# A 16-head int8 attention: another order of copies, exponents and maxima, and two row operations on another engine

### Which function is being tuned?

```python
def _L2_xattn_ref(x, cond, mask, wq, bq, wk, bk, wv, bv, wo, bo):
    q = _w8a8_linear(x, wq, bq).reshape(B, N, H, D).transpose(0, 2, 1, 3)
    k = (cond @ wk.T + bk).reshape(B, L, H, D).transpose(0, 2, 1, 3)
    v = (cond @ wv.T + bv).reshape(B, L, H, D).transpose(0, 2, 1, 3)
    scores = jnp.einsum('bhnd,bhld->bhnl', q, k) * inv_sqrt_d + mask[:, None]
    attn = jax.nn.softmax(scores, axis=-1)
    o = jnp.einsum('bhnl,bhld->bhnd', attn, v)
    o = o.transpose(0, 2, 1, 3).reshape(B, N, C)
    return _w8a8_linear(o, wo, bo)
...
x = x + _L2_xattn_ref(_layernorm(x, axis=-1), ctx_2048, mask_BxSxS2_ff0, ...)
```

### What was edited?

ScalarE takes step s's copy before its exponent, not behind it. VectorE copies three units of eight (2, 4 and 6) instead of the odd ones, ScalarE the other five. VectorE takes the maximum of the first unit of a group at the end of its step, behind that step's copy and other work. GpSimd normalises the rows of sequences 1 to 3 and adds the output bias to the residual ahead of time; VectorE adds the product to that residual one step later than before, and takes the moments one step later still.

```diff
@@ -1832,6 +1832,9 @@
     return tasks
 
 
+VECTOR_COPIES = (2, 4, 6)
+
+
 def int8_attention(nc, w, resid, semaphores, shared_in):
 
     with ExitStack() as ctx:
...
@@ -1912,6 +1915,14 @@
 
             return u // U, u // H2 % TB, u % H2 // HG, u % HG
 
+        def by_vector(u):
+            return u % 8 in VECTOR_COPIES
+
+        def copies(u):
+
+            n = sum(by_vector(i) for i in range(u + 1))
+            return u + 1 - n, n
+
         def head(g, i):
             return g % NK * 2 * HG + 2 * i + g // NK
 
@@ -1949,7 +1960,10 @@
 
             def rows(b, j):
                 t = b * TB + j
-                link(nc.vector.tensor_scalar(xn[:, j, :], resid[:, t, :], mv[:, t, 0:1], rstd[:, t:t + 1], ALU.subtract, ALU.mult))
+                if b:
+                    dve.wait_ge(xn_ready, t - TB + 1)
+                else:
+                    link(nc.vector.tensor_scalar(xn[:, j, :], resid[:, t, :], mv[:, t, 0:1], rstd[:, t:t + 1], ALU.subtract, ALU.mult))
                 row_scales(xn[:, j], row["xmax"][:, t:t + 1], row["xs"][:, t:t + 1], row["xinv"][:, t:t + 1], xinv_ready)
 
             def clip_rows(b, j):
@@ -1981,7 +1995,7 @@
                 dve.wait_ge(probsT_psum, u + 1)
                 if u >= 2 * HG:
                     dve.wait_ge(av_done, u // HG - 1)
-                nc.vector.tensor_copy(probsT[:, u % (2 * HG)].rearrange("p k q -> p (k q)"), ps_t[:, u % 2]).then_inc(odd_taken, 1)
+                nc.vector.tensor_copy(probsT[:, u % (2 * HG)].rearrange("p k q -> p (k q)"), ps_t[:, u % 2]).then_inc(dve_copied, 1)
 
             def take_output(b, j):
                 t = b * TB + j
@@ -2005,10 +2019,13 @@
                 t = b * TB + j
                 dve.wait_ge(y_psum, t + 1)
                 nc.vector.scalar_tensor_tensor(y[:], ps_m[:, 0:D], row["os"][:, t:t + 1], wrow[:, 1], ALU.mult, ALU.mult).then_inc(y_taken, 1)
+
+            def add_rows(t):
                 dve.wait_ge(y_taken, t + 1)
-                link(nc.vector.tensor_tensor(y[:], y[:], bo[:], ALU.add))
-                dve.wait_ge(dve_chain, chain[0])
+                dve.wait_ge(bo_added, t + 1)
                 nc.vector.tensor_tensor(resid[:, t, :], y[:], resid[:, t, :], ALU.add).then_inc(y_added, 1)
+
+            def moments(t):
                 dve.wait_ge(y_added, t + 1)
                 take_moments(dve, t)
 
@@ -2045,12 +2062,12 @@
             take_queries(0)
             dve.wait_ge(pads_ready, 2)
             take_values(0, 1)
-            for s in range(UT + 12):
+            for s in range(UT + 14):
                 b, at = s // U, s % U
                 kind, tb, a = tasks.get(s - 1, (None, 0, 0))
-                if s < UT:
+                if s < UT and s % HG:
                     maximum(s)
-                if s >= 2 and s % 2 and s - 2 < UT:
+                if s >= 2 and s - 2 < UT and by_vector(s - 2):
                     take_probs(s - 2)
                 if kind == "v":
                     take_values(tb, a)
@@ -2060,6 +2077,10 @@
                     take_output(tb, a)
                 if kind == "y":
                     add_output(tb, a)
+                for before, step in ((2, add_rows), (3, moments)):
+                    earlier = tasks.get(s - before, (None, 0, 0))
+                    if earlier[0] == "y":
+                        step(earlier[1] * TB + earlier[2])
                 if kind == "sum":
                     ahead.mean(dve, sums)
                 if 0 < b < B and at in VECTOR_AT:
@@ -2074,6 +2095,8 @@
                 if tasks.get(s + 1, (None,))[0] == "back":
                     _, tb, a = tasks[s + 1]
                     clip_output(tb * TB + a)
+                if s < UT and s % HG == 0:
+                    maximum(s)
 
         @block.gpsimd
         def _(pool):
@@ -2091,15 +2114,39 @@
                     pool.wait_ge(max_ready, since + n - lo)
                     ahead.quantise(pool, n)
 
+            def rows(b):
+                for j in range(TB):
+                    t = b * TB + j
+                    if t == TB:
+                        pool.wait_ge(ln_ready, 1)
+                    pool.wait_ge(x16_ready, t - TB + 1)
+                    nc.gpsimd.tensor_scalar(xn[:, j, :], resid[:, t, :], mv[:, t, 0:1], rstd[:, t:t + 1], ALU.subtract, ALU.mult).then_inc(xn_ready, 1)
+
+            def add_bo(b):
+                for j in range(TB):
+                    t = b * TB + j
+                    if b:
+                        pool.wait_ge(xn_ready, t - TB + 1)
+                    else:
+                        pool.wait_ge(x16_ready, t + 1)
+                    nc.gpsimd.tensor_tensor(resid[:, t, :], resid[:, t, :], bo[:], ALU.add).then_inc(bo_added, 1)
+
             half = 9 * PIECES // 2
-            for b in range(3):
-                add_biases(b)
-            ahead.row_gpsimd(pool, 0)
-            quantise(0, half, 54)
-            add_biases(3)
-            ahead.row_gpsimd(pool, 1)
-            quantise(half, 2 * half, 88)
-            ahead.row_gpsimd(pool, 2)
+            add_biases(0)
+            pool.wait_ge(w_loaded, w_count)
+            for b in range(B):
+                if b + 1 < B:
+                    pool.wait_ge(max_ready, b * U + 4)
+                    rows(b + 1)
+                add_bo(b)
+                if b + 1 < B:
+                    add_biases(b + 1)
+                if b:
+                    ahead.row_gpsimd(pool, b - 1)
+                if b == 1:
+                    quantise(0, half, 50)
+                if b == 2:
+                    quantise(half, 2 * half, 88)
 
         @block.scalar
         def _(act):
@@ -2138,7 +2185,7 @@
                 act.wait_ge(probsT_psum, u + 1)
                 if u >= 2 * HG:
                     act.wait_ge(av_done, u // HG - 1)
-                nc.scalar.copy(probsT[:, u % (2 * HG)].rearrange("p k q -> p (k q)"), ps_t[:, u % 2]).then_inc(even_taken, 1)
+                nc.scalar.copy(probsT[:, u % (2 * HG)].rearrange("p k q -> p (k q)"), ps_t[:, u % 2]).then_inc(act_copied, 1)
 
             def take_heads(t):
                 act.wait_ge(av_done, NG * (t + 1))
@@ -2176,10 +2223,10 @@
             for s in range(UT + 12):
                 b, at = s // U, s % U
                 kind, tb, a = tasks.get(s - 1, (None, 0, 0))
+                if s >= 2 and s - 2 < UT and not by_vector(s - 2):
+                    take_probs(s - 2)
                 if s < UT:
                     exponent(s)
-                if s >= 2 and s % 2 == 0 and s - 2 < UT:
-                    take_probs(s - 2)
                 if s % 3 == 0 and 2 <= s // 3 < 2 + 3 * PIECES:
                     ahead.size(act, s // 3 - 2)
                 if 0 < b < B and at == 14:
@@ -2256,15 +2303,15 @@
             def transpose_probs(u):
                 pe.wait_ge(probs_ready, u + 1)
                 if u >= 2:
-                    pe.wait_ge(even_taken if u % 2 == 0 else odd_taken, u // 2)
+                    pe.wait_ge(dve_copied if by_vector(u - 2) else act_copied, copies(u - 2)[by_vector(u - 2)])
                 for k in range(KM):
                     last = nc.tensor.transpose(ps_t[:, u % 2, k * P:(k + 1) * P], probs[:, u % 3, k * P:(k + 1) * P], ident[:])
                 last.then_inc(probsT_psum, 1)
 
             def weighted_values(n):
                 b, j, g, _ = unit(n * HG)
-                pe.wait_ge(even_taken, 2 * (n + 1))
-                pe.wait_ge(odd_taken, 2 * (n + 1))
+                for copied, most in zip((act_copied, dve_copied), copies((n + 1) * HG - 1)):
+                    pe.wait_ge(copied, most)
                 pe.wait_ge(v_taken, 2 * (b + 1))
                 if g == 0 and n:
                     pe.wait_ge(oT_taken, n // NG)
```

More of the change, by code:

```diff
@@ L1878, in int8_attention @@
                              "wT_psum", "wT_ready", "diag_ready", "wrow_psum", "wrow_ready"))
-        dve_chain = sem("dve_chain")
+        dve_chain, xn_ready, bo_added = sem("dve_chain"), sem("xn_ready"), sem("bo_added")
         ctx_loaded = [sem("ctx_even"), sem("ctx_odd")]
         (k_psum, k_taken, v_psum, v_taken, xinv_ready, x_rounded, x16_ready, x_psum, x_taken, q_psum, q_taken, q_ready,
-         turn_psum, turn_taken, scores_ready, max_ready, probs_ready, probsT_psum, even_taken, odd_taken, av_done, oT_taken,
+         turn_psum, turn_taken, scores_ready, max_ready, probs_ready, probsT_psum, act_copied, dve_copied, av_done, oT_taken,
          o_psum, o_taken, oinv_ready, o_rounded, o16_ready, back_psum, back_taken, y_psum, y_taken, y_added) = (
@@ L1886, in int8_attention @@
                 "q_taken", "q_ready", "turn_psum", "turn_taken", "scores_ready", "max_ready", "probs_ready", "probsT_psum",
-                "even_taken", "odd_taken", "av_done", "oT_taken", "o_psum", "o_taken", "oinv_ready", "o_rounded", "o16_ready",
+                "act_copied", "dve_copied", "av_done", "oT_taken", "o_psum", "o_taken", "oinv_ready", "o_rounded", "o16_ready",
                 "back_psum", "back_taken", "y_psum", "y_taken", "y_added"))
```

### What does the profiler show before the change?

The page is one execution under the profiler, slowest core; times in us unless marked ns, Lnnn a source line. Parts: engine busy times, 40 slices in busy tenths (PEclk is TensorE's granted clock), DMA queues, the critical chain, the costliest instruction groups (busy, mean ns, idle before and its releaser), DMA issues. The chain is left out here.

```text
span 1950.8 us, 28495 instructions
## 1 busy us (share of the span) xinstructions
PE 1766.4 (91%) x9993; PEld 1198.1 (61%) x10004; DVE 1167.4 (60%) x2699; ACT 979.7 (50%) x1895; POOL 290.7 (15%) x308
## 2 busy tenths in 40 slices
PE   5899999998999999998678886689999999998998
PEld 3455556874884786686445554456747667476555
DVE  4533247657656665765767786876576565754322
ACT  2211146657556655655666665446556465563110
POOL 1032212003023022111100340810000000000212
PEclk9899999999999999999899998889999999998999
DMA  6044020000000000002200001230000000000210
GB/s 251 12 147 140 34 77 1 1 1 11 1 1 11 1 1 1 1 1 72 104 2 12 2 2 67 97 123 1 1 12 1 11 1 1 1 1 1 66 44 33
DMA packets 21772, 65.60 MB, mean 34 GB/s; under 512 B 2960, under 2 KB 6000, under 8 KB 19200
## 3 DMA queue, kind: packets, MB, share of 16 engines
q1 hardware_dynamic: 21632, 63.79, 9.3%
HBM read 62.43 MB, written 1.34 MB: 33 GB/s over the span
## 5 line engine op out<-in xcount | busy, mean ns | idle before, releaser
L813 PE MATMUL l1x_ps_o<-l1x_probsT,l1x_v 128*128 128x128 f32 x1408 | 178.0, 275 | 0.0
L813 PEld LDWEIGHTS l1x_ps_o<-l1x_probsT,l1x_v 128*128 128x128 f32 x1408 | 167.5, 192 | 1.4 <-issue 1.4
L705 ACT ACTIVATE l1x_probs<-l1x_ps_s,l1x_small 128x640 f32<-128x640 f32 (+1 forms) x128 | 120.0, 938 | 94.8 <-DVE l1x_small L541 92.9
L539 DVE TENSOR_REDUCE l1x_small<-l1x_ps_s 128x1 f32<-128x640 f32 (+1 forms) x128 | 113.8, 889 | 71.6 <-PE l1x_ps_s L790 71.5
L693 ACT ACTIVATE l1x_probs<-l1x_probs,l1x_small 128x640 f32<-128x640 f32 (+1 forms) x128 | 113.0, 883 | 70.1 <-DVE l1x_small L561 70.1
L787 PE MATMUL l1x_ps_s<-l1x_kT,l1x_qT 128*128 128x512 f32 x256 | 133.5, 603 | 7.2 <-ACT l1x_probs L705 7.2
L813 PE MATMUL l3x_ps_o<-l3x_probsT,l3x_v 128*128 128x128 f32 x1024 | 135.6, 275 | 0.0
L787 PE MATMUL l3x_ps_s<-l3x_kT,l3x_qT 128*128 128x512 f32 x256 | 131.4, 595 | 3.1 <-ACT l3x_qT L673 3.1
L693 ACT ACTIVATE l3x_probs<-l3x_probs,l3x_small 128x512 f32<-128x512 f32 x128 | 92.6, 723 | 74.7 <-DVE l3x_small L561 74.7
L2135 ACT ACTIVATE l2x_probs<-l2x_masked,l2x_negmax 128x512 f32<-128x512 f32 x128 | 92.0, 721 | 68.5 <-DVE l2x_negmax L1977 68.2
L813 PEld LDWEIGHTS l3x_ps_o<-l3x_probsT,l3x_v 128*128 128x128 f32 x1024 | 124.6, 192 | 1.9 <-issue 1.4
(11 more groups left out here) (410 smaller groups left out, 3552.9 us busy)
## 6 DMA issues: line engine op xcount, KB each, us to landing
l0f_gate<-l0f_gate_rows SPq DMA_DIRECT2D x32, 256.0 KB
weights<-in_ctxT SPq DMA_DIRECT2D x10, 512.0 KB, 4.2
weights<-in_l0f_d SPq DMA_DIRECT2D x1, 2176.0 KB, 23.5
weights<-in_l0f_g SPq DMA_DIRECT2D x1, 2112.0 KB, 15.4
weights<-in_l0f_u SPq DMA_DIRECT2D x1, 2112.0 KB, 19.9
l0x_ctxT<-in_ctxT SPq DMA_DIRECT2D x4, 512.0 KB, 8.9
l0x_ctx<-in_ctx SPq DMA_DIRECT2D x4, 512.0 KB, 9.6
weights<-in_l1x_wq SPq DMA_DIRECT2D x1, 2048.0 KB, 8.0
```

What stands on the lines that cost most here:

```text
L539: c = link(nc.vector.tensor_reduce(negmax[:, u:u + 1], ps_s[:, u % 2, 0:keys(j)], AX_X, ALU.max, negate=True))
L705: nc.scalar.activation(probs[:, x % 3, 0:keys(j)], src, ACT.Exp, bias=negmax[:, u:u + 1], scale=query_rs(u) if rope else -1.0, accum_out=r ...
L813: last = nc.tensor.matmul(ps_o[:, h, :], v[:, k, g * HD:(g + 1) * HD], probsT[:, u % 2, k, :], start=(k == 0), stop=(k == n - 1))
```

### How fast was the old version?

| | |
|---|---|
| time, median of 3 runs (lowest to highest) | 1951.45 us (1943.66 to 1954.07) |
| the profiled execution: its own time, its span | 1952.54 us, 1950.8 us |
| busy over the whole span: TensorE, VectorE, ScalarE, GpSimd | 91%, 60%, 50%, 15% |
| maxima of the sublayer, first and last start | 981.7 us, 1191.7 us |
| mean of one: maximum (L1977), exponent (L2135), copy by VectorE (L1984), by ScalarE (L2141) | 687, 721, 688, 568 ns |
| busy in 1030 to 1082 us: TensorE, VectorE, ScalarE, GpSimd | 44.16, 41.41, 35.90, 10.15 us of 52 |
| bias addition (L2009), residual addition (L2011), row normalisation (L1952), one each | 0.43, 0.43, 0.41 us |

### What was expected?

No engine full, a loop between engines sets the pace: about 20 groups at +1.15 us, eight at +0.6 and three at +1.2 give some +31 us, earlier late maxima return 2 us; predicted 1980 us, range 1963 to 1995.

### Did it help?

Slower: a run takes 2.4% more time than it did.

The changed kernel takes 1997.88 us (median of 4 runs, 1995.99 to 1999.01) against 1952.76 us for the kernel before (median of 4, 1943.66 to 1955.46): a ratio of 1.0241, 95% interval 1.0218 to 1.0264. It is 45 us slower.

The account below looks back on a forecast made before the run.

Parts of the forecast that it names:

- The direction and its cause: Whole kernel: slower, 1980 us, chance 0.81 of over 0.5%, because VectorE's copy of head 4n-2 precedes each group's first maximum.
- The claim that this loop sets the pace: Attention sublayer: no engine is full; a loop between engines sets the pace, 5.72 us from scores to next scores.
- the maximum near 2.35 us: Group's first step: the copy ends near 2.35 us after the scores; the maximum starts there instead of at 1.20 us.
- the group at about 6.9 us: Group without other work: grows from 5.72 to about 6.9 us by the new link in the loop.
- ScalarE's part: Loop behind the first maximum: stays as long, one copy between first and second exponents, which start 1.09 us apart.
- The sum over the groups: The 32 groups: 20 at +1.15 us, eight at +0.6, three with row scales at +1.2, some +31; late maxima return 2.
- that sum's silent assumption: TensorE in all groups: the sum names only longer groups and earlier late maxima, with no term for TensorE's clock.
- The strongest way to the other side: VectorE's backlog sets most groups; moved work and earlier ScalarE copies save 0.5 us each: 1936 us; faster by over 0.5%: 0.11.

### Why was the prediction right and wrong?

The prediction was 1980 us, slower, between 1963 and 1995 us. The direction and its cause were right; the measured 1997.88 us lies above the range.

The cause. VectorE's copy of head 4n-2, next to last of the group before, was put ahead of the first maximum of the group of heads 4n to 4n+3. That head's transposes are on TensorE's list behind the group's scores, so the copy can't start until 1.77 us after the scores start, and the maximum that could start at 1.20 us waits till 2.38 us. The maximum is in the loop that sets the pace (scores, first maximum, exponent, ScalarE copy, second exponent, transposes, weighted values, next scores), so a group without much other work grew from 5.72 to 6.88 us. With the first maximum alone put back ahead of the copy, the kernel took 1950.03 us, a ratio of 0.9985 (0.9974 to 0.9996) to the kernel before: all 45 us were gone. With the maximum left last in its step, but VectorE copying heads 1, 3 and 7 of eight, so that ScalarE has that copy, it took 1932.79 us: neither the place of the maximum nor the rest of the change costs the time, but this copy on VectorE ahead of this maximum.

The claim that this loop sets the pace held in the groups without much other work, and so did its terms there. The forecast had the maximum near 2.35 us and the group at about 6.9 us; the trace has 2.38 and 6.88 us. ScalarE's part was forecast unchanged at 1.09 us between the two exponents, and was 1.09 us. On that part the Trainium skill (ScalarE: Activation LUTs, What ACT_TABLE_LOAD costs) puts an activation with a per-row bias at about 280 ns + 0.833 ns for each element of a row, and the overlap of two in a row at about 93 ns; by it 512 elements make an estimate of 0.71 us. The trace agrees nearly: 0.72 us shown, and 0.63 us from the exponent's start to that of the copy behind it.

The sum over the groups (about 1.15 us in 20, 0.6 us in eight, 1.2 us in three, less 2 us) fits what the longer loop costs in total: with TensorE's gap filled by ten small transposes a group, which bring the granted clock back to 0.99 and leave the length of an undisturbed group as it was, the kernel took 1982.29 us, 30 us more than the kernel before that ran beside it. Group by group the fit is rougher, so some of it is luck: in that kernel's trace 22 groups grew by 1.1 to 1.5 us and five by 0.5 to 0.8 us, one grew by 2.6 us at a clock of 0.83, and two that had been at a lower clock before (0.83 and 0.84) became 1.9 us shorter together.

The step that failed is that sum's silent assumption that TensorE's instructions last as long as before: a term for TensorE's clock stood at nothing. A longer group leaves TensorE idle longer: the gap ahead of the transposes of a group's first head was 1.6 us in the median of the groups (at most 2.5 us), where it had been 0.9 us (at most 2.3 us). The granted clock of the stage fell from 0.98 to 0.91, to 0.80 in some stretches, and weighted values on the loop took up to 1.91 us instead of 1.07 us, scores up to 2.07 us instead of 1.14 us. Filling the gap gave back 15.6 us, a third of the loss, all of it in groups that had been at a lower clock, and that is the term the prediction lacked. The trace of the kernel before shows it already: two of its groups had a clock of 0.83 and 0.84 and weighted values of 1.91 us. The Trainium skill (TensorE: Matmul & The Clock Gate, Part 1: The HAM clock gate) says that "the default state is throttled, and activity releases the throttle". On the second half these runs agree: instructions without any use, in the gap, raised the granted clock and made the kernel faster.

The strongest way to the other side was that VectorE's backlog sets most groups, so that moving its work to GpSimd would save 0.5 us in each (1936 us). It did not set most of them: in the kernel before, seven of 32 first maxima started 2.1 to 2.5 us after the scores, behind a product, bias addition, residual addition and moments on VectorE, and all the others but two at 1.2 us. What the moved work is worth doesn't follow from the 0.15% that was gained with the maximum first and all the rest of the change in place, as two effects cancel there. Six of those late groups (the seventh is the last, without an end) became 5.1 us shorter together, and the other 25 became 4.8 us longer, with VectorE's copy now ahead of the second maximum. With VectorE copying heads 1, 3 and 7 instead of 2, 4 and 6, from the second group on the first maximum starts 1.20 to 1.35 us after the scores, and the second exponent 0.62 us behind the first in most groups: the kernel took 1932.79 us, 1% faster than before, its 31 groups 17.0 us shorter, and 9.9 us of that in the same six. Two of the six had been at a lower clock, so this is not the backlog alone. How much of the gain the row work on GpSimd has, and how much the new order of copies, was not separated.

### What carries over to other kernels?

Where engines run their lists in order, ask of every instruction that is put ahead of one on the loop not only how long it takes but when its input is there: here a copy of 0.69 us cost 1.16 us a group, because its input was made behind the scores that fed the maximum. Give such a copy to an engine that would be waiting anyway, as ScalarE was here (1932.79 us instead of 1997.88 us). When a forecast makes TensorE's gaps longer, add a term for its granted clock, from rows at the lower level; filler in the gap, and a comparison group by group, tells how large it was.

### What was not expected of the hardware?

Work that leaves the result untouched made the kernel faster: ten transposes of the identity in each of 31 groups (39.0 us of busy time in the trace) took 15.6 us off the time. And the lower clock added to a loss that came from the order of VectorE's list: 30 us became 45 us.
